# Score-stack loads regrouped as 24-row transfers, and two of eight C products moved from VectorE to GpSimd

**Profiler page.** The page is one execution under the profiler, slowest core; times in us unless marked ns, Lnnn a source line. Parts: engine busy times, 40 slices in busy tenths (PEclk is TensorE's granted clock), DMA queues, the critical chain, the costliest instruction groups (busy, mean ns, idle before and its releaser), DMA issues.

```text
span 945.3 us, 12082 instructions
## 1 busy us (share of the span) xinstructions
PE 661.9 (70%) x3939; PEld 403.1 (43%) x3939; DVE 638.6 (68%) x1230; ACT 428.6 (45%) x896; POOL 345.2 (37%) x328
## 2 busy tenths in 40 slices
PE   3248664896769775878589676977588668866455
PEld 1124343543535454435454453545444454444124
DVE  1725067587868586877858686858688667855581
ACT  1212432582548253743458154825374327622532
POOL 5512122291319222653238131922265004500550
PEclk9995977899888988897889987898789779966795
DMA  4111110231043201320123104320142003100310
GB/s 128 60 79 42 61 47 28 105 118 79 1 132 104 84 15 46 143 102 41 46 109 106 71 0 132 103 84 13 46 147 94 40 14 128 54 1 6 135 44 7
DMA packets 39871, 65.99 MB, mean 70 GB/s; under 512 B 6705, under 2 KB 29058, under 8 KB 37506
## 3 DMA queue, kind: packets, MB, share of 16 engines
q1 hardware_dynamic: 37666, 64.57, 19.8%
q10 hardware_dynamic: 2176, 1.05, 0.4%
HBM read 57.68 MB, written 7.86 MB: 69 GB/s over the span
## 4 chain that ended last, share of the span: by engine, by line
PE 43%; DVE 28%; DMA 11%; issue 10%; ACT 5%; POOL 1%; SPq 1%; DVEq 0%; ACTq 0%; POOLq 0%
PE ps_s L1036 14%; PE ps_f L1036 8%; PE ps_v L1036 8%; DMA x_tm<-in_L_attn_x_dram 6%; PE ps_n L1036 6%; PE ps_y L1036 6%; DVE mx L897 4%; DMA stack_mem<-stack_dram 3%; DVE shared L997 3%; DVE x L834 2%; DVE y_out L834 1%; DVE bn L821 1%; DVE newton L814 1%; PE ps_f L1040 1%; DMA lmem<-x 1%
## 5 line engine op out<-in xcount | busy, mean ns | idle before, releaser
L581 POOL TENSOR_TENSOR shared<-u,bcrow 128x1024 f32<-128x1024 f32 x64 | 199.2, 3117 | 145.0 <-DVE u L986 94.4
L897 DVE TENSOR_REDUCE mx<-ps_s 128x2 f32<-128x512 f32 (+1 forms) x192 | 127.4, 687 | 81.1 <-PE ps_s L1036 79.7
L997 DVE TENSOR_TENSOR_SCAN shared<-ps_f,shared 128x512 f32<-128x512 f32 x128 | 149.9, 1209 | 43.8 <-PE ps_y L1036 19.3
L1036 PE MATMUL ps_s<-stack_mem 72*128 72x128 bf16 (+3 forms) x1024 | 156.0, 275 | 10.4 <-ACT probs L669 4.9
L1036 PE MATMUL ps_y<-shared,ident 128*128 128x512 f32 x256 | 123.7, 613 | 30.6 <-DVE shared L1002 30.5
L752 ACT ACTIVATE ps_f<-delta,amat 128x255 f32<-128x255 f32 x256 | 109.6, 473 | 50.4 <-DVE shared L997 30.1
L669 ACT ACTIVATE probs<-ps_s 128x512 f32<-128x512 f32 x192 | 105.0, 594 | 35.6 <-PE ps_s L1036 34.2
L1036 PEld LDWEIGHTS ps_s<-stack_mem 74*128 74x128 bf16 (+1 forms) x1024 | 88.6, 109 | 69.3 <-issue 23.7
L1036 PEld LDWEIGHTS ps_y<-shared,ident 128*128 128x128 f32 x256 | 44.5, 192 | 84.1 <-DVE shared L1002 48.1
L1002 DVE TENSOR_TENSOR shared<-shared,bcrow 128x1024 f32<-128x1024 f32 x64 | 78.4, 1225 | 2.2
L1036 PE MATMUL ps_s<-causal,ident_bf 128*128 128x256 bf16 (+1 forms) x192 | 66.9, 357 | 7.7 <-DVE mx L897 3.9
(11 more groups left out here) (205 smaller groups left out, 1045.7 us busy)
## 6 DMA issues: line engine op xcount, KB each, us to landing
bcrow<-bc_dram SPq DMA_DIRECT2D x64, 512.0 KB, 4.0
stack_mem<-stack_dram SPq DMA_DIRECT2D x16, 576.0 KB
stack_mem<-stack_dram SPq DMA_DIRECT2D x48, 192.0 KB
stack_dram<-parts SPq DMA_DIRECT2D x24, 256.0 KB, 3.0
x_tm<-in_L_attn_x_dram ACTq DMA_DIRECT2D x8, 128.0 KB, 9.3
xb<-in_L_attn_x_dram SPq DMA_DIRECT2D x8, 128.0 KB, 2.1
out_dram<-y_out SPq DMA_DIRECT2D x8, 128.0 KB, 1.9
fmem<-in_L_attn_conv_w_dram SPq DMA_DIRECT2D x1, 512.0 KB
```

What stands on the lines that cost most here:

```text
L581: G.tensor_tensor(bx[:, j % 2], u[:].unsqueeze(2).to_broadcast(S4), bcrow[:, j % RING, 0].unsqueeze(1).to_broadcast(S4), ALU.mult).then_in ...
L897: V.tensor_reduce(mx[:, a, min(i, 1), hd[0]:hd[-1] + 1:2], ps_s[:, n % 2].rearrange("p (h n) -> p h n", h=len(hd)), AX.X, ALU.max).then_in ...
L997: V.tensor_tensor_scan(hs[:, j % HB, c].rearrange("p n t -> p (n t)"), ps_f[:, c, :], bx[:, j % 2, c].rearrange("p n t -> p (n t)"), 0.0, ...
L1036: return nc.tensor.matmul(o, lhsT, rhs, start=start, stop=stop, **kw)
```

**Timings so far.**

| what | value |
|---|---|
| time, median of 3 runs | 953.11 us (951.97 to 953.21) |
| the profiled execution: time, span | 947.06 us, 945.3 us |
| busy: TensorE, VectorE, ScalarE, GpSimd | 70%, 68%, 45%, 37% of the span |
| chain that ended last: TensorE, VectorE, DMA | 43%, 28%, 11% |
| in it: DMA into `x_tm`, DMA `stack_dram` to `stack_mem` | 6%, 3% |
| `x_tm` load, 128 KB, issue to landing (median) | 9.3 us |
| `xb` load, also 128 KB | 2.1 us |
| B products on GpSimd (L581) | 64, 199.2 us, 3117 ns each |
| scans on VectorE (L997) | 128, 149.9 us, 1209 ns each |
| C products on VectorE (L1002) | 64, 78.4 us, 1225 ns each |
| DMA of the stack, each sequence | 2 of 576 KB, 6 of 192 KB |

**Reference program.**

```python
# L0 attention, 16 heads of width 8: two score matrices per head
std_logits = einsum('bhqd,bhkd->bhqk', q, k) * scale
geo_logits = einsum('bqhi,bkhi->bhqk', read_lines, J_write) * inc_scale
std_attn, geo_attn = softmax(masked std_logits), softmax(masked geo_logits)
...
# L1 "mamba": D = 256 channels, N = 16 states
A_disc = exp(delta[..., None] * A)
B_x = delta[..., None] * Bm[:, :, None, :] * x1[..., None]
def step(hc, inp):
    a, b = inp
    hc = a * hc + b
    return (hc, hc)
_, hs = lax.scan(step, h0, (Ad_t, Bx_t))
y = einsum('tbdn,btn->btd', hs, Cm)
y = silu(g) * y
```

**Modification.** The 72 rows of each stack are put in another order, the same for both sides: row 3k + i instead of blocks of 24. Each side is filled by three transfers of 24 rows that write every third partition, so a stack takes six transfers of 192 KB where it took one of 576 KB and three of 192 KB. In each new transfer the outermost dimension of the source and of the destination goes over the 8 head dimensions, or over 24 partitions; before it was the three copies. The semaphore counts follow. In each sequence the C products of j = 2 and j = 5 are issued on GpSimd, behind the B products of j = 3 and j = 6. The order lists are shifted as well.

```diff
-POOL_HC = ()
+POOL_HC = (2, 5)
...
     "pool": {
-        "core": [-2, 52],
+        "core": [-2, 43],
...
         "products": [71.1, 74.1, 77, 80.1, 83.7, 93.5, 96.5, 99.4],
+        "scan": [83.4, 96.6],
...
     "act": {
-        "scan": [67.4, 68.2, 74.2, 75.5, 78, 79.2, 81.7, 82.9, 85.7, 86.5, 89, 90.1, 96.3, 97.6, 100.4, 101.6],
+        "scan": [67.4, 69, 71.4, 74.4, 74.5, 79.2, 81.7, 82.9, 85.7, 86.5, 89, 92.1, 96.3, 97.6, 100.4, 101.6],
...
     "pe": {
-        "scan": [68, 71.6, 75.6, 89.5, 93, 100.7, 105.7, 109.4],
-        "norm_std": [97.4],
+        "scan": [68, 71.6, 75.6, 86.2, 89.7, 97.5, 102.5, 106.4],
+        "norm_std": [104.7],
...
-                            sp.wait_ge(stack_r[a], f * 64)
+                            sp.wait_ge(stack_r[a], f * 96)
...
-                    sp.dma_start(stack[0:KROWS, 2 + a].rearrange("p h n -> p (h n)"),
-                                 stack_dram[2 + a].rearrange("i (d h) n -> (i d) (h n)", d=DH).unsqueeze(0).to_broadcast([3, 3 * DH, H * T])).then_inc(stack_r[a], 16)
-                    for i in range(3):
-                        rows = slice(i * 3 * DH, (i + 1) * 3 * DH)
-                        sp.dma_start(stack[rows, a].rearrange("p h n -> p (h n)"),
-                                     stack_dram[a, i].rearrange("(d h) n -> d (h n)", d=DH).unsqueeze(0).to_broadcast([3, DH, H * T])).then_inc(stack_r[a], 16)
+                    for side in (2 + a, a):
+                        for i in range(3):
+                            src = stack_dram[side].rearrange("i (d h) n -> d i (h n)", d=DH)
+                            if side == a:
+                                src = src[:, i].unsqueeze(1).to_broadcast([DH, 3, H * T])
+                            sp.dma_start(stack[i:KROWS:3, side].rearrange("p h n -> p (h n)"), src).then_inc(stack_r[a], 16)
...
-                        pe.wait_ge(stack_r[a], f * 64 + 64)
+                        pe.wait_ge(stack_r[a], f * 96 + 96)
```

More of the change, by code:

```diff
@@ L40 @@
     "sp": {
-        "lora_ffn": [27.4, 49.9],
+        "lora_ffn": [26.4, 59.4],
         "prep": [45.8, 57.7, 61.4, 63.8, 97.9, 101.2],
-        "core": [52.8, 55.9, 56.2, 75, 85.5],
+        "core": [52.8, 55.9, 56.2, 75, 80.2],
         "rows": [68.7, 71.2, 71.5, 71.8, 72.1, 82.9, 87.2, 90.1, 93.8],
@@ L46 @@
     "pool": {
-        "core": [-2, 52],
+        "core": [-2, 43],
         "prep": [15.5, 28.9, 40.6, 44.3],
-        "lora_ffn": [29.2],
+        "lora_ffn": [31.2],
         "mamba": [68.9],
         "products": [71.1, 74.1, 77, 80.1, 83.7, 93.5, 96.5, 99.4],
+        "scan": [83.4, 96.6],
     },
     "act": {
-        "prep": [0, 10.4, 12.8, 14.2, 16.4, 17.9, 19.1, 25.9, 38, 42.3],
-        "core": [0.3, 68.9, 69.5, 70, 70.5, 71, 73.2, 73.7, 75, 76.2, 76.8, 77.3, 80, 83.6, 84.2, 84.7, 85.2, 87.3,
-                 87.8, 88.3, 90.9, 91.5, 92, 93.7, 94.3, 95.2, 97.1],
+        "prep": [0, 10.4, 12.8, 14.2, 16.4, 17.9, 19.1, 25.9, 38, 43.7],
+        "core": [0.3, 68.9, 69.5, 70, 70.5, 71, 72.7, 73.2, 74.6, 75.8, 76.3, 78.7, 82.6, 84.4, 84.9, 85.5, 85.6,
+                 86.8, 87.4, 87.9, 90.5, 91, 91.5, 93.3, 93.8, 94.7, 96.6],
         "norm": [12.1, 14.6],
-        "mamba_out": [17.2],
-        "lora_ffn": [22, 32.9, 41.9],
+        "mamba_out": [14.8],
+        "lora_ffn": [22, 33.9, 42.9],
         "ffn": [25.7, 28.8, 41.1, 45.7],
-        "mamba": [49.1, 52.1, 58.1, 62.2, 63.8],
-        "scan": [67.4, 68.2, 74.2, 75.5, 78, 79.2, 81.7, 82.9, 85.7, 86.5, 89, 90.1, 96.3, 97.6, 100.4, 101.6],
+        "mamba": [49.1, 51.3, 57.3, 62.2, 63.8],
+        "scan": [67.4, 69, 71.4, 74.4, 74.5, 79.2, 81.7, 82.9, 85.7, 86.5, 89, 92.1, 96.3, 97.6, 100.4, 101.6],
     },
@@ L65 @@
         "mamba_out": [3.7, 10.3, 14.8],
-        "norm": [4.6, 7.8, 11.7],
+        "norm": [3.8, 8.4, 12.1],
         "core": [5.5, 6.2, 9, 9.7, 20.4, 21, 22.5, 24.3, 25.8, 34.1, 34.7, 36.7, 40.5, 45.6, 46.2, 47.4, 53.8, 55.5,
@@ L69 @@
         "ffn": [15.8, 17.4, 17.8, 18.4, 19.4, 26.6, 29.4, 30.3, 31.4, 33.3, 39.2, 41.3],
[L70 to L74, removed]
+        "prep": [20.9, 22.3],
+        "lora_ffn": [23.9, 25.9, 34.8, 34.9],
+        "mamba": [44.6, 49.9, 60.9],
+        "scan": [67.3, 68.5, 69.7, 71.3, 72.5, 73.8, 75, 76.2, 78.6, 79.8, 81.1, 82.3, 83.5, 84.7, 89.6, 90.8, 93.3,
+                 94.5, 97.3, 98.7, 99.9, 101.2],
         "norm_std": [110.4],
@@ L78 @@
         "norm": [0, 2.2, 3.7],
[L79 to L87, removed]
-        "scan": [68, 71.6, 75.6, 89.5, 93, 100.7, 105.7, 109.4],
-        "norm_std": [97.4],
+        "prep": [0.9, 2.8, 3.9, 5.8, 7.4, 9.2, 25.8],
+        "core": [0.8, 1.9, 4.1, 5.1, 7.3, 7.6, 17.7, 20.3, 21.5, 24.7, 25.2, 32, 35.5, 35.6, 37, 43, 49.7, 50.1, 51,
+                 52.8, 53.4, 54.2, 54.3, 54.4, 54.5, 54.6, 54.7, 55, 60.1, 60.7, 61.3, 62, 63.3, 64.1, 64.4, 64.9,
+                 65.5, 66, 66.7, 69.7, 71.2, 73.8, 74.2, 74.5, 75.1, 77.3, 77.7, 78, 78.7, 80.8, 81.2, 81.5, 82.4,
+                 84.6, 84.9, 85.3, 85.6, 86.9],
+        "mamba_out": [4.8],
+        "lora_ffn": [13.5, 15.9, 21.6, 24.8, 26.9, 28],
+        "ffn": [16.6, 19.2, 22.5, 22.6, 30.4, 32.8],
+        "mamba": [42.2, 44.9, 50.7, 51.8],
+        "scan": [68, 71.6, 75.6, 86.2, 89.7, 97.5, 102.5, 106.4],
+        "norm_std": [104.7],
     },
```

**Estimate beforehand.** It took TensorE's wait for `x_tm`, with VectorE behind it, to bound the steady turn, and GpSimd to become the scan's bound. Sum: 953 - 22 - 8.5 + 6 = 928.5, given as 930 us, range 914 to 947.

**After the run.** Run time went down by 4.8%.

The changed kernel takes 906.95 us (median of 4 runs, 903.87 to 913.05) against 953.16 for the kernel before on the same chip: a ratio of 0.952 with a 95% interval of 0.946 to 0.958. The forecast was 930, with a range of 914 to 947; the gain is 46 us where 23 were expected.

The account below looks back on a forecast made before the run.

Parts of the forecast that it names:

- Three engines become eight: Stack transfers: outermost dimension 8 for 3 gives eight engines, about 210 GB/s for 79, and 11 to 12 us for 29.
- The wait for the input goes: End of a steady turn: TensorE's 2.96 us wait for `x_tm` goes, 21 to 24 us over seven or eight turns.
- The start gains 8.5 us: Start of the run: nothing hides the stack load, so its faster transfer saves 8 to 9 us once.
- the two terms of the transfers: In the sum: 22 us for TensorE's wait in the turns and 8.5 us for the stack load at the start.
- GpSimd becomes the bound and costs 0.5 to 1 us a turn: Scan: ten products make GpSimd the bound, a loss of 4 to 8 us in all; 6 in the sum.
- The order lists bring nothing of their own: Order lists: the sum has no term for them; only ScalarE's earlier exponentials were to meet part of GpSimd's loss.
- a hint at ScalarE's exponentials: ScalarE's earlier exponentials were to meet part of GpSimd's loss of 4 to 8 us; no size of their own.

**Why the prediction was wrong.**

The direction was right and the main mechanism too; the size was half of what came. The forecast was 23 us of gain, the measurement 46.

**The main cause.** The change is two gains of about equal size, and the prediction counted one. With the stack transfers alone the kernel took 923.5 us against 947.2 (ratio 0.974). With the new order lists on top, and all C products still on VectorE, it took 903.6 us in the same group of runs: the lists alone bring 19.9 us. Moving the two C products as well changed nothing that can be told from noise: a ratio of 0.952 with the move and 0.956 without, with overlapping intervals, and a steady turn of 95.57 us in both. The other way round, with everything but the spread over eight engines, the kernel took 924.5 us (0.975).

**Three engines become eight: right.** The prediction read 3 of 16 engines from a DMA share of 0.19 and said that the outermost dimension of 3 was the reason. In the changed kernel the share is about a half, and the stack's traffic ends 6 us behind its last issue instead of 25 us. With the same twelve transfers and only the source nested 3 by 8 again, share (0.19 to 0.20), rate (77 to 79 GB/s) and TensorE's wait for the input (2.2 us in that turn) came back. The Trainium skill has the rule, in "DMA: Bandwidth & Descriptors", section "Why a DMA increments its semaphore by 16 and not by 1": the engines used are the largest number up to 16 that divides the slowest dimension on both sides. By that rule the source and the destination give 3 engines for 3 and 24, and 8 for 8 and 24; the traces agree, with shares of 0.19 and about a half. The same section says that a transfer issued from the sync engine gets the lowest-numbered engines; no run here shows which ones they were.

**The wait for the input goes: right, but mis-sized.** The forecast took 2.96 us off each of seven or eight turns, 22 us. In the turn, the piece from the gating of the scan's result (`y<-ps_y,gsilu`) to the next sum (`z<-ps_n,xb`) shrank by 4.2 us (8.28 to 4.08). Behind its wait TensorE had run at a granted clock of 0.50 to 0.65 for 4 us, and without the wait it stays at 1.00 there. The windows of the kernel before, behind the wait:

```profile
528.00:530.00 2.00, 1.78 (x11) 1.39 (x12) 0.51 (x1) 0.39 (x1) 0.00 (x0) 0.65 0.18 74
530.00:532.00 2.00, 2.00 (x12) 2.00 (x11) 0.82 (x2) 0.17 (x1) 0.00 (x0) 0.50 0.21 86
```

But the wait stood in only five turns of the kernel before. And with the transfers alone later pieces of the turn grew by 0.8 us, so the turn fell by 3.4 us (102.4 to 98.98).

**The start gains 8.5 us: mis-sized.** With the transfers alone it gained 3.9 us. Before the change TensorE stood there 9.14 us for the input and then only 2.34 us for the stack. With the transfers alone the input, issued at 44.7 us in the midst of the stack's traffic, reached it at 55.15 us instead of 53.70, and the first product with the stack started at 56.02 instead of 57.10. Together the two terms of the transfers, 30.5 us in the sum, measured 23.7.

**GpSimd becomes the bound and costs 0.5 to 1 us a turn: wrong for the turn.** The prediction priced all ten products at the pace that eight had beside VectorE's C products, 3.4 us. Removing two of these also removes what slowed GpSimd: its B products take 2.86 us in the mean with the move and 3.12 without it, under the same lists, and its C products take 2.35. A GpSimd product takes 2.34 us beside a scan and 3.32 when a C product of VectorE runs ahead of it; a C product takes 1.23 us alone and 3.40 when GpSimd came first. The Trainium skill says in "SBUF — State Buffer", section "Who interferes with whom", that the shared port pair is an exclusive lock, and that a VectorE instruction with two inputs in SBUF contends with a GpSimd instruction that reads SBUF. The traces agree: each side's longer time is about its own plus what was left of the other's. Under the new lists the stretch from `u`, the input of the scan, to the next gating took 37.1 us with the move and 37.0 without. Under the old lists, with the new transfers, it took 39.3 with the move and 38.2 without, which is the loss that was forecast; but other pieces of the turn took it back, and the turn was 98.97 us against 98.98. In both cases the loss stayed in the last scan, with no attention work beside it: 2.7 us with the new lists. That the transfers' excess of 6.8 us in the sum and this loss of 6 us nearly cancel is luck.

**The order lists bring nothing of their own: this step failed.** The sum had no term for them but a hint at ScalarE's exponentials, and they brought 19.9 us. One number of them, GpSimd's sum into `xb` ahead of the third bf16 part (43 for 52), was worth 1.7% of the time: putting the old value back into the changed kernel gave 916.5 us, a ratio of 0.969 instead of 0.952. With the old order GpSimd's 2.12 us instruction ran into VectorE's two scalings of the output, which then took 2.5 us instead of 0.60. This collision stood in the trace of before (2.48 us for a pair that takes 0.60 in the last turns), and the diff moved the instruction away. The stretch from `u` to the next gating is also shorter with the lists: 1.2 us without the C move (38.2 to 37.0) and 2.2 us with it (39.3 to 37.1). VectorE's wait for TensorE's sum in that stretch was 2.8 us in the kernel before and is 1.4 us in the changed one.

**What stays open.** The collision alone doesn't carry the 15 us that its entry is worth. With the transfers and that entry the pair was quick again, but the profiled turn stayed at 98.98 us, since the stretch at 1.2 GHz had grown; the median fell by 1%. How much of the lists' 20 us is the order itself and how much is where the clock falls was not separated, and the other entries were not tried one by one.

**What to carry to other kernels.**

Read a low, flat DMA share as a count of engines (0.19 is 3 of 16) and look at the outermost dimension of both sides; nesting the same bytes 8 by 3 instead of 3 by 8 was worth 2.5% here. When VectorE and GpSimd both work from SBUF, look for pairs of instructions that take far longer than elsewhere: which of the two starts first is set by the order lists, and a diff of mere numbers can be half of a gain. When a load is to land earlier, look at what else its reader waits for in that place. A product moved to a slower engine should be priced at its time without the ones that leave, and once more in the part of the run where nothing else fills the waits.

**What the runs showed of the hardware.**

A steady turn can keep its length while its parts change. Kernels with different work in a turn had turns that agree to 0.02 us: 98.98, 98.98 and 98.97 us with the transfers alone, with the `xb` entry added and with the C products moved, and 95.57 us with and without the two C products on GpSimd in the changed kernel. What one part of the turn gave was taken back by another: the same 492 matmuls of a turn kept TensorE busy for 77.1, 79.7 and 76.4 us in the first three, and for 76.3 us in the changed kernel, whose mean granted clock in the turn is 0.91 against 0.87 before. In these kernels the clock fell in or just behind the stretch where TensorE waits for the quantized input from VectorE and was busy for about half of the time (2.39 of 4.66 us, then 2.96 of 5 in the changed kernel). That the clock is what holds the turn at one length is a reading of these rows; no run changed the clock alone. So a change of 1 or 2 us in such a loop can show nothing (the pair 1.9 us quicker, the turn still 98.98 us), or more than its size (one turn of 98.8 us against 95.57 when a single entry was put back).
